# Feed-forward products from unsplit fp32 operands in an eight-core attention and expert kernel

### What is the reference?

```python
# per core: x [2, 112, 256], ctx [2, 375, 256]; all arithmetic fp32
x = x + tanh(g_xattn) * attention(ctx, layernorm(x), Wq, Wkv, Wo, ...)
#   16 heads of 64, keys and values from 375 context rows and the 112 rows of x
h = layernorm(x)                                   # the feed-forward block
scores = softmax(h @ gate_w.T)                     # 4 experts
topk_w, topk_idx = top_k(scores, 2); topk_w = topk_w / (topk_w.sum() + 1e-20)
comb = sum(one_hot(topk_idx, 4) * topk_w)
g = silu(einsum('nh,eih->eni', h, eg))             # 256 -> 688, each of 4 experts
u = einsum('nh,eih->eni', h, eu)
y_exp = einsum('eni,ehi->enh', g * u, ed)          # 688 -> 256
y = einsum('enh,ne->nh', y_exp, comb)
y = y + silu(h @ sg.T) * (h @ su.T) @ sd.T         # the shared expert
x = x + tanh(g_ffn) * y
```

### What does the change do?

The feed-forward products take the raw fp32 weights and fp32 activations, with one matmul of the program for each product in place of three. The high and low parts of the experts' weights, of the tokens and of the hidden units are no longer made. Each of the five experts has a buffer of its own; the loads of experts 2 to 4 are released by the end of the attention output product. Attention keeps its split operands, and the parts of its key and value weights get buffers of their own. In the trace an fp32 matmul of the program is two instructions (the 14 calls of `keep_clock` are 28 instructions), an fp32r matmul is one.

```diff
...
@@ -90,8 +82,6 @@
 
         x1 = sb(life, "x1", [L, B, D])
         raw0 = sb(life, "raw0", [P, FW])
-        w_h0 = sb(life, "w_h0", [P, FW], F32R)
-        w_l0 = sb(life, "w_l0", [P, FW], F32R)
         ident = sb(life, "ident", [P, P])
         gates = sb(life, "gates", [P, 2])
         tgate = sb(life, "tgate", [P, 2])
@@ -136,6 +126,8 @@
         nmax = sb(one, "nmax", [L, B * H])
         rsum = sb(one, "rsum", [L, B * H])
         rinv = sb(one, "rinv", [L, B * H])
+        wkv_hi = sb(one, "wkv_hi", [P, 2 * C * INNER], F32R)
+        wkv_lo = sb(one, "wkv_lo", [P, 2 * C * INNER], F32R)
         prob = sb(one, "prob", [L, 4, KW])
         probT = sb(one, "probT", [KR, 4, KT, L])
         o_h = sb(one, "o_h", [P, PAIRS, L], F32R)
@@ -146,19 +138,14 @@
 
         two = ExitStack()
         raw1 = sb(two, "raw1", [P, FW])
-        xn_h = sb(two, "xn_h", [P, C, N], F32R)
-        xn_l = sb(two, "xn_l", [P, C, N], F32R)
-        assert FW + 2 * C * N <= B * (2 * CT + 1) * D + C * INNER
-        w_h1 = sb(two, "w_h1", [P, FW], F32R)
-        w_l1 = sb(two, "w_l1", [P, FW], F32R)
-        w_h2 = sb(two, "w_h2", [P, FW], F32R)
-        w_l2 = sb(two, "w_l2", [P, FW], F32R)
+        assert FW <= B * (2 * CT + 1) * D + C * INNER
+        raw2 = sb(two, "raw2", [P, FW])
+        raw3 = sb(two, "raw3", [P, FW])
+        raw4 = sb(two, "raw4", [P, FW])
         sl = sb(two, "sl", [P, 2, N])
         sl_rows = sb(two, "sl_rows", [L, B, TOKENS * P])
         h_rows = sb(two, "h_rows", [L, B, TOKENS * P])
-        hf = sb(two, "hf", [P, 2, N])
-        h_h = sb(two, "h_h", [P, M6, N], F32R)
-        h_l = sb(two, "h_l", [P, M6, N], F32R)
+        h = sb(two, "h", [P, M6, N])
         lg = sb(two, "lg", [L, B, E])
         lmax = sb(two, "lmax", [L, B])
         ex = sb(two, "ex", [L, B, E])
@@ -173,10 +160,9 @@
         winv = sb(two, "winv", [L, B])
         comb = sb(two, "comb", [L, B, E])
         two.close()
-        raws = [raw0, raw1]
-        w_h, w_l = [w_h0, w_h1, w_h2], [w_l0, w_l1, w_l2]
-        wkv_h = w_h0[:, 0:2 * C * INNER].rearrange("p (k c n) -> p k c n", k=2, c=C)
-        wkv_l = w_l0[:, 0:2 * C * INNER].rearrange("p (k c n) -> p k c n", k=2, c=C)
+        raws = [raw0, raw1, raw2, raw3, raw4]
+        wkv_h = wkv_hi[:, :].rearrange("p (k c n) -> p k c n", k=2, c=C)
+        wkv_l = wkv_lo[:, :].rearrange("p (k c n) -> p k c n", k=2, c=C)
         wkv_raw = raw0[:, 0:2 * C * INNER].rearrange("p (k c n) -> p k c n", k=2, c=C)
         wo_raw = raw0[:, 0:PAIRS * D].rearrange("p (j d) -> p j d", j=PAIRS)
 
...
@@ -339,7 +307,7 @@
                          ).then_inc(gw_in, 16)
 
             def load_expert(e):
-                raw = raws[e % 2]
+                raw = raws[e]
                 sp.dma_start(raw[:, 0:GUW].rearrange("p (c i) -> p c i", c=C),
                              gate_upT[e].rearrange("(c p) i -> p c i", p=P)
                              ).then_inc(expert_in[e], 16)
@@ -358,10 +326,9 @@
             sp.wait_ge(wv_lo, 2)
             sp.wait_ge(wo_lo, 2)
             load_expert(0)
+
+            sp.wait_ge(wo_done, B)
             for e in range(2, E1):
-
-                sp.wait_ge(w_lo_pool, pool_chunks(e - 2))
-                sp.wait_ge(w_lo_dve, dve_chunks(e - 2))
                 load_expert(e)
             for b in range(B):
                 sp.wait_ge(y_out, B * E + b + 1)
@@ -638,18 +605,14 @@
                                    gw[:, c, :], start=(c == 0), stop=(c == C - 1))
                 mm.then_inc(gated, 1)
 
-            def token_products(b, w, xs, first, last, which="gate and up"):
-
-                for name, to, at, signal in (("gate", t_gb[b], 0, t_gate),
-                                             ("up", t_ub[b], MT * P, t_up)):
-                    if name not in which:
-                        continue
+            def token_products(b):
+
+                for to, at, signal in (t_gb[b], 0, t_gate), (t_ub[b], MT * P, t_up):
                     for c in range(C):
-                        mm = pe.matmul(to[0:L, 0:TOKENS * P], xs[:, c, b * L:(b + 1) * L],
-                                       w[:, c * GU + at:c * GU + at + TOKENS * P],
-                                       start=(first and c == 0), stop=(last and c == C - 1))
-                    if last:
-                        mm.then_inc(signal, 1)
+                        mm = pe.matmul(to[0:L, 0:TOKENS * P], xnT[:, c, b * L:(b + 1) * L],
+                                       raws[0][:, c * GU + at:c * GU + at + TOKENS * P],
+                                       start=(c == 0), stop=(c == C - 1))
+                    mm.then_inc(signal, 1)
 
             def turn_units(b):
 
@@ -665,16 +628,15 @@
             def hidden(n):
 
                 e, m = divmod(n, M6)
-                wh, wl = w_h[e % 3], w_l[e % 3]
+                w = raws[e]
                 if m == 0:
-                    pe.wait_ge(w_lo_pool, pool_chunks(e))
+                    pe.wait_ge(expert_in[e], 64)
                 if n == TOKENS:
-                    pe.wait_ge(w_lo_pool, pool_chunks(e))
 
                     pe.wait_ge(t_silu, B)
                 elif n == TOKENS + 1:
 
-                    pe.wait_ge(t_lo, 1)
+                    pe.wait_ge(t_units, 1)
                 else:
 
                     pe.wait_ge(h_mul, done(n - 2))
@@ -683,59 +645,35 @@
                             else [(2 * MT * P, 64 + REST, gb, gate_mm)])
                 for at, width, to, signal in products:
                     for c in range(C):
-                        cols = slice(c * GU + at, c * GU + at + width)
-                        mm = three(to[n % 2][0:width, 0:N], wh[:, cols], wl[:, cols],
-                                   xn_h[:, c, :], xn_l[:, c, :], c == 0, c == C - 1)
+                        mm = pe.matmul(to[n % 2][0:width, 0:N],
+                                       w[:, c * GU + at:c * GU + at + width], xnT[:, c, :],
+                                       start=(c == 0), stop=(c == C - 1))
                     mm.then_inc(signal, 1)
 
             def down(n, batches):
 
                 e, m = divmod(n, M6)
-                wh, wl = w_h[e % 3], w_l[e % 3]
+                r = ROWS[m]
                 if n < TOKENS:
-                    pe.wait_ge(t_lo, batches[0] + 1)
+                    pe.wait_ge(t_units, batches[0] + 1)
                 else:
-                    pe.wait_ge(h_lo_done, done(n))
+                    pe.wait_ge(h_mul, done(n))
                 if m == 0:
-                    pe.wait_ge(w_lo_dve, dve_chunks(e))
-
                     if e == 1:
                         pe.wait_ge(route, 2)
                     if e >= 2:
                         pe.wait_ge(y_out, B * (e - 1))
-                cols = slice(GUW + m * D, GUW + (m + 1) * D)
                 for b in batches:
-                    tok = slice(b * L, (b + 1) * L)
-                    to = yb[e % 2][b][0:L, 0:D]
-                    if m == MT:
-
-                        pe.matmul(to, h_h[:, m, tok], wh[:, cols], start=False, stop=False)
-                        mm = pe.matmul(to, h_h[ROWS[m], m, tok], wl[ROWS[m], cols],
-                                       start=False, stop=True)
-                    else:
-                        mm = three(to, h_h[:, m, tok], h_l[:, m, tok], wh[:, cols],
-                                   wl[:, cols], m == 0, False)
-                    mm.then_inc(down_mm, 1)
-
-
-
-
+                    pe.matmul(yb[e % 2][b][0:L, 0:D], h[r, m, b * L:(b + 1) * L],
+                              raws[e][r, GUW + m * D:GUW + (m + 1) * D],
+                              start=(m == 0), stop=(m == MT)).then_inc(down_mm, 1)
 
             routing(0)
-
-            pe.wait_ge(w_hi_dve, TOKEN_CHUNKS)
-            token_products(0, w_h[0], xn_h, True, False)
-            token_products(0, w_h[0], xn_l, False, False)
-
-            pe.wait_ge(w_lo_pool, TOKEN_CHUNKS)
-            token_products(0, w_l[0], xn_h, False, True, "gate")
+            pe.wait_ge(expert_in[0], 64)
+            token_products(0)
             turn_ffn(1)
-            token_products(0, w_l[0], xn_h, False, True, "up")
-            pe.wait_ge(xn_hi_done, B)
-            token_products(1, w_h[0], xn_h, True, False)
-            token_products(1, w_l[0], xn_h, False, False)
-            pe.wait_ge(xn_lo_done, B)
-            token_products(1, w_h[0], xn_l, False, True)
+            pe.wait_ge(xnT_done, B)
+            token_products(1)
             turn_units(0)
             routing(1)
             hidden(TOKENS)
...
@@ -912,42 +832,29 @@
             heads_hi(5)
 
             act.activation(unread[:, :], ident[:, 0:1], ACT.Silu)
-            for i in range(EARLY):
-                expert_hi(1, i)
-            tokens_hi(1)
-
             def silu_rows(b):
                 act.wait_ge(t_gate, b + 1)
                 act.activation(sl_rows[:, b, :], t_gb[b][0:L, 0:TOKENS * P], ACT.Silu
                                ).then_inc(t_silu, 1)
 
```

(124 more changed lines are left out.)

### What did one profiled run look like?

One profiled execution on the slowest core, in us unless ns is written; L12 is line 12 of the kernel. 1 busy time (PEld: TensorE's weight loads), 2 busy tenths in 40 slices (PEclk: granted clock), 3 DMA queues, 4 the chain that ended last, 5 costly groups with the idle time before them and its releaser, 6 DMA issues.

```text
span 207.6 us, 3502 instructions; the slowest of 8 cores (204.7 to 207.6 us)
## 1 busy us (share of the span) xinstructions
PE 181.8 (88%) x1276; PEld 151.4 (73%) x1276; DVE 155.9 (75%) x313; ACT 107.1 (52%) x229; POOL 94.8 (46%) x95
## 2 busy tenths in 40 slices
PE   7159997999999999999999759199964999999994
PEld 7058875976777777777767657179864999989993
DVE  0788996698888766458458965846699799999863
ACT  2242999837986676737556324056460164562120
POOL 1449255905682222224425853862693087492000
PEclk9757999999999999999999967979997699999998
DMA  3895600057008400000000000009391048000001
GB/s 100 177 331 191 197 11 0 2 185 242 3 0 265 166 0 3 0 0 0 3 2 5 0 0 0 0 15 335 122 330 57 0 145 281 5 0 0 3 0 44
DMA packets 10380, 16.70 MB, mean 80 GB/s; under 512 B 1230, under 2 KB 8316, under 8 KB 10364
## 3 DMA queue, kind: packets, MB, share of 16 engines
q1 hardware_dynamic: 10364, 16.49, 25.4%
HBM read 16.26 MB, written 0.23 MB: 79 GB/s over the span
## 4 chain that ended last, share of the span: by engine, by line
PE 62%; DVE 18%; DMA 7%; issue 5%; ACT 5%; SPq 1%; POOL 0%; DVEq 0%; ACTq 0%
PE bank L376 10%; PE bank L377 8%; PE bank L378 8%; PE bank L422 8%; PE bank L547 7%; PE bank L521 6%; DMA raw<-in_downT 5%; PE bank L503 3%; PE bank L431 3%; PE bank L506 3%; DVE frow L1106 3%; DMA ctx_raw<-in_ctx 3%; DVE q_l L1040 2%; DVE h_l L1290 2%; DVE rows L995 2%
## 5 line engine op out<-in xcount | busy, mean ns | idle before, releaser
L1383 POOL TENSOR_TENSOR w_l<-raw,w_h 128x540 fp32r<-128x540 f32 x30 | 42.1, 1430 | 20.4 <-ACT w_h L852 20.0
L1373 POOL TENSOR_SCALAR prob<-prob,rinv 112x487 f32<-112x487 f32 x32 | 22.0, 700 | 43.9 <-DVE rinv L1068 43.9
L376 PE MATMUL bank<-xn_h,w_h 128*128 128x224 f32 (+1 forms) x94 | 27.2, 290 | 4.6 <-DVE hf L1276 4.5
L819 ACT ACTIVATE prob<-bank,nmax 112x487 f32<-112x487 f32 x32 | 21.0, 662 | 18.7 <-DVE nmax L1061 18.7
L940 ACT ACTIVATE sl<-bank 128x224 f32<-128x224 f32 (+1 forms) x26 | 9.2, 355 | 34.2 <-PE bank L378 34.1
L377 PE MATMUL bank<-xn_h,w_l 128*128 128x224 f32 (+1 forms) x94 | 26.6, 283 | 0.0
L378 PE MATMUL bank<-xn_l,w_h 128*128 128x224 f32 (+1 forms) x94 | 26.5, 282 | 0.0
L1061 DVE TENSOR_REDUCE nmax<-bank 112x1 f32<-112x487 f32 x32 | 19.7, 658 | 5.2 <-PE bank L506 5.0
L376 PEld LDWEIGHTS bank<-xn_h,w_h 128*128 128x128 f32 (+1 forms) x94 | 18.7, 198 | 5.7 <-DVE hf L1276 5.1
L1031 DVE TENSOR_TENSOR keys<-bank,keys 64x488 fp32r<-64x488 f32 x32 | 21.2, 664 | 1.8 <-ACT keys L790 1.2
L852 ACT ACTIVATE w_h<-raw 128x540 fp32r<-128x540 f32 x32 | 19.1, 647 | 3.2 <-DMA raw<-in_downT 2.1
(11 more groups left out here) (140 smaller groups left out, 446.7 us busy)
## 6 DMA issues: line engine op xcount, KB each, us to landing
raw<-in_gate_upT SPq DMA_DIRECT2D x5, 1392.0 KB, 8.4
raw<-in_downT SPq DMA_DIRECT2D x5, 640.0 KB, 9.1
raw<-in_wkv SPq DMA_DIRECT2D x4, 256.0 KB, 6.7
wq<-in_wq SPq DMA_DIRECT2D x1, 1024.0 KB, 9.1
raw<-in_wkv SPq DMA_DIRECT2D x2, 512.0 KB, 9.9
raw<-in_wo SPq DMA_DIRECT2D x1, 1024.0 KB, 6.1
ctx_raw<-in_ctx SPq DMA_DIRECT2D x6, 125.0 KB
raw<-in_downT SPq DMA_DIRECT2D x10, 64.0 KB, 9.0
```

What stands on the lines that cost most here:

```text
L376: pe.matmul(out_ap, s_hi, m_hi, start=start, stop=False)
L819: act.activation(prob[:, n % 4, 0:SK], score_banks(b, j)[u][0:L, 0:SK], ACT.Exp, bias=nmax[:, n:n + 1], accum_out=rsum[:, n:n + 1]).then_i ...
L1373: pool.tensor_scalar(prob[:, n % 4, 0:SK], prob[:, n % 4, 0:SK], rinv[:, n:n + 1], 1.0, ALU.mult, ALU.mult).then_inc(normed, 1)
L1383: pool.tensor_tensor(w_l[e % 3][:, chunk(i)], raws[e % 2][:, chunk(i)], plain(w_h[e % 3][:, chunk(i)]), ALU.subtract).then_inc(w_lo_pool, 1)
```

### How long did it take before?

| what | before |
|---|---|
| median of 3 runs | 209.4 us (209.28 to 221.81) |
| profiled execution: time, span of its slowest core | 209.75 us, 207.6 us |
| TensorE busy | 181.8 us (88%), 1276 matmuls |
| VectorE, ScalarE, GpSimd busy | 155.9, 107.1, 94.8 us |
| first feed-forward matmul (routing) starts | 126.09 us |
| last matmul of TensorE ends, by the start of the last add | 204.64 us |
| granted clock, 100 to 125, 125 to 132, 132 to 140 us | 0.91, 0.83, 0.79 |
| granted clock, 140 to 155, 155 to 168, 168 to 192 us | 1.00, 0.74, 1.00 |
| TensorE waits in 118 to 208 us | 4.7 (a VectorE row), 4.5 (a VectorE product), 3.6 (no named cause) |
| one cast of a 128x540 chunk on VectorE, undisturbed | 0.43 us |

### What was expected?

TensorE was taken to bound feed-forward: start 120.5 us plus 77.6 (76.5 work, 1.1 waits) gives 198, last add and store 3 make span 201, and 2.1 above the span gives 203.3 us; range 198.5 to 209.5.

### What happened to the run time?

The kernel now needs 5.6% less time.

The changed kernel is faster: the ratio of its time to the time before is 0.944 (95% interval 0.942 to 0.947). Some executions of either kernel fell into a slower state of the chip and are left out of the times and ratios.

The account below looks back on a forecast made before the run.

Parts of the forecast that it names:

- The hole of 3.6 us ahead of attention's last weighted sum: Before feed-forward, TensorE idled 3.60 us as the last probability copy stood behind four casts taking 5.41 us; it would go.
- The start of feed-forward: TensorE's first feed-forward matmul would come near 120.5 us, not 126.1.
- The slow clock behind the hole: TensorE ran half-clocked after the idle; products between 121.7 and 126.1 us would take about 2.4 us, not 4.4.
- The 4.7 us and the 4.5 us wait: TensorE idled 4.72 us for a row GpSimd slowed, and later 4.5 us; both would go, with the slow clock behind.
- an fp32 product is four passes, in two instructions: On TensorE, each fp32 matmul is two instructions at two cycles a column, so four passes a product.
- the price of a pass: In feed-forward, 2.2 columns per ns at full clock: an fp32 product of 224 columns costs 0.41 us, of 256 0.465.
- 1.1 us of small waits: TensorE's small waits in feed-forward, taking the stage from 76.5 us of work to 77.6.
- The way to a slower end: Each fp32 instruction might expose 40 ns of weight load, on 324 instructions: 13 us come back, time 216 us.
- the loads land long before use: Expert weight loads, all released at 121 us, would land long before use.

### Why was the prediction right in direction and too low in size?

The main cause of the 11.7 us gain: the change ended GpSimd's subtractions of weights, which had slowed VectorE and through it starved TensorE. With those 30 subtractions alone taken out of the kernel before, and its 1276 matmuls kept, it ran in 188.5 us instead of 209.4, 21 us less, and TensorE's three holes (3.6, 4.7 and 4.5 us) were gone. Against this stand the fp32 products, which cost 10 us: three fp32r matmuls in their place ran in 187.5 us, where the changed kernel took 197.7. 21 gained and 10 paid make 11, within 1 us of the gain measured.

Point by point:

- The hole of 3.6 us ahead of attention's last weighted sum was put down to four casts that GpSimd stretched from 1.6 to 5.4 us. Right. With expert 0's split (eight casts, eight subtractions) put back into the changed kernel, read by no product, the four casts took 5.15 us, the hole was 3.25 us and the time 204.3 us; with its eight casts alone the four took 1.57 us, there was no hole, and the time was 197.9 us. The trace gives that hole no releaser ("issue"); the copy that TensorE's next matmuls read started at 120.99 us, behind the casts, and TensorE went on at 121.70. The Trainium skill, "SBUF — State Buffer", section "Who interferes with whom", says that VectorE and GpSimd share a port pair, which one of them holds for a whole instruction while the other is blocked; casts and scalar operations can take it in their two-port form, and an operation with two SBUF inputs contends with a GpSimd operation that reads SBUF. The trace agrees, with casts of 0.43 us alone and up to 2.1 us beside GpSimd's subtractions, and the two-input routing steps 0.16 and 1.26 us.
- The start of feed-forward was forecast for 120.5 us; it came at 120.25. The slow clock behind the hole was counted too, rightly: it was granted at 0.50 from 121.7 to 126.1 us before and is 1.00 now, and 16 matmuls that took 1.76 us behind the hole take about half of that.
- The 4.7 us and the 4.5 us wait and the slow clock behind them were forecast to go. They went; one wait of 0.5 us is left. The granted clock is 1.00 in every stretch from 118 to 180 us, where it was 0.83, 0.79 and 0.74 after the holes before.
- That an fp32 product is four passes, in two instructions, was right. The Trainium skill, "FP8 and Floating Point Precision", section "TensorE Precision Notes", counts the same four. The trace agrees: 0.378 us for a product of 224 columns is 2.37 columns per ns if it is four passes, close to one column a cycle at 2.4 GHz.
- The step that failed is the price of a pass. It was sized at 2.2 columns per ns, taken from an fp32r matmul of 488 columns (0.222 us) and carried over to fp32. An fp32 instruction runs at 2.37: 0.378 us a product of 224 columns and not 0.41, 0.43 us one of 256 and not 0.465, 0.88 us one of 512 and not 0.93. Over the stage's 94 products of 224 columns, 60 of 256 and 8 of 512 that is 3.0 + 2.1 + 0.4 = 5.5 us too much. The forecast also had 1.1 us of small waits in the stage where 0.5 came; about 0.8 us the other way belongs to no one term. The stage was forecast at 77.6 us and took 72.3, and that difference of 5.3 us is nearly all of the 5.6 us between the 203.3 us forecast and the 197.7 measured. The low end of the range, 198.5 us, was too high as well: the executions took 197.7 to 198.5 us. The gain forecast, 6.1 us, was about half of the one measured.
- The way to a slower end, fp32 instructions that expose their weight loads by 40 ns each, didn't come: 0.189 us an instruction leaves 2 ns over 448 columns at 2.4 GHz. By the Trainium skill, "TensorE: Matmul & The Clock Gate", section "Wait — 56ns, not 53.3ns?", a warm matmul in a back-to-back row takes its columns at 2.4 GHz and about 2.5 ns more. For the fp32 instruction the trace agrees (448 columns, 0.189 us). An fp32r matmul of this kernel, each with a weight load of its own, took 0.11 us for 224 columns, where an estimate by that rule is 0.096; here the measurement decides.
- That the loads land long before use was right, and it rests on the five buffers: with two raw weight buffers in turn in the changed kernel, a core waited 3.3 us for them.

### What carries over to other kernels?

Before pricing a change by the engine that is busiest, ask which engine's instructions run longer than the same form does elsewhere in the trace: a cast of 0.43 us that takes 1.3 on average in one stretch, beside a busy GpSimd, points at more time than the cast is worth. Work given to GpSimd, off the critical path by itself, can cost the critical path when VectorE's next operations are ones that TensorE waits for: here 30 subtractions cost 21 us. Whether VectorE would have done them more cheaply was not tried. And take the rate of a pass from an instruction of the same data type at the same clock: a rate carried over from fp32r made a sum of 162 products 5.5 us too long.

### What did the runs show of the hardware?

- One VectorE operation was held up across several GpSimd ones in a row. The row that takes 0.41 us by itself ran from 128.77 to 134.25 us before, as long as these lines of GpSimd last:

```profile
128.70 1.33 POOL L1383 TENSOR_TENSOR w_l<-raw,w_h 128x540 fp32r<-128x540 f32 x1
...
128.77 5.48 DVE L1106 TENSOR_SCALAR frow<-x,fmv,frstd 112x256 f32<-112x256 f32 x1 [0.45 <-POOL frstd L1352]
...
129.98 0.28 POOL L1431 MEMSET h_h<- 128x224 f32 x1
130.23 3.87 POOL L1383 TENSOR_TENSOR w_l<-raw,w_h 128x540 fp32r<-128x540 f32 x3
```

  With expert 0's split alone put back into the changed kernel, one subtraction of 1.32 us ran beside this row, and the row took 1.41 us.

- A pass of fp32 (two to an instruction) takes its columns faster than an fp32r matmul does: 224 columns in 0.094 us (half of 0.189) against 0.111, with the same 128 by 128 stationary operand. With fp32r, 224 columns took 0.105 us when the stationary operand had 112 columns. Why was not tried.
- Here the waits cost more than their length: in the kernel before, 12.8 us of waits came with granted clocks of 0.50 to 0.83 in the stretches behind them, and 21 us went when their cause did.
